# Causal mask products of an attention kernel that write 64 instead of 128 output partitions

**Profiler page.** One profiled execution on the slowest core, in us unless ns is written; L12 is line 12 of the kernel. 1 busy time (PEld: TensorE's weight loads), 2 busy tenths in 40 slices (PEclk: granted clock), 3 DMA queues, 4 the chain that ended last, 5 costly groups with the idle time before them and its releaser, 6 DMA issues.

```text
span 770.0 us, 21075 instructions
## 1 busy us (share of the span) xinstructions
PE 650.1 (84%) x7426; PEld 378.6 (49%) x7426; DVE 555.9 (72%) x1306; ACT 463.9 (60%) x862; POOL 310.8 (40%) x525
## 2 busy tenths in 40 slices
PE   2569998476559999999999999999999887479996
PEld 1259998243213443334333433343334336269996
DVE  6654443877769999999999999899999109554442
ACT  3415554372227778777777777777777774415553
POOL 5047775442222343224322443144223313057774
PEclk9859999688759999999999999999999999759999
DMA  9853311968310112012101210122010003233211
GB/s 286 216 135 104 87 54 42 223 228 277 137 52 3 51 52 53 4 50 54 52 10 44 53 52 6 49 53 52 19 36 4 5 2 110 85 95 105 85 51 39
DMA packets 61617, 59.94 MB, mean 78 GB/s; under 512 B 9241, under 2 KB 49033, under 8 KB 61516
## 3 DMA queue, kind: packets, MB, share of 16 engines
q1 hardware_dynamic: 56396, 45.74, 20.9%
q0 software_dynamic: 5120, 12.85, 5.8%
HBM read 34.74 MB, written 23.73 MB: 76 GB/s over the span
## 4 chain that ended last, share of the span: by engine, by line
PE 62%; DVE 24%; issue 4%; ACT 4%; DMA 3%; POOL 3%; POOLq 0%; SPq 0%; DVEq 0%; ACTq 0%
DVE mxb L657 14%; PE ps L826 14%; PE ps L1381 10%; PE ps L1393 9%; PE ps L783 9%; PE ps L807 6%; PE ps L777 4%; PE ps L836 2%; DVE stats L1112 2%; PE ps L750 2%; ACT arena L577 2%; POOL arena L537 1%; PE ps L1355 1%; PE ps L743 1%; PE ps L1373 1%
## 5 line engine op out<-in xcount | busy, mean ns | idle before, releaser
L657 DVE TENSOR_REDUCE mxb<-ps 128x4 f32<-128x512 f32 x576 | 357.4, 683 | 28.6 <-PE ps L783 24.9
L577 ACT ACTIVATE arena<-ps 128x1024 f32<-128x1024 f32 (+3 forms) x384 | 297.1, 816 | 94.5 <-PE ps L807 88.7
L826 PE MATMUL ps<-arena 128*32 128x256 f32 (+3 forms) x3072 | 183.1, 336 | 4.8 <-POOL arena L537 3.5
L1288 ACT ACTIVATE arena<-ps,arena 128x128 f32<-128x128 f32 x312 | 89.0, 368 | 104.5 <-PE ps L1381 104.5
L537 POOL TENSOR_SCALAR_AFFINE_SELECT arena<-arena 128x256 f32<-128x256 f32 x256 | 101.2, 405 | 122.7 <-ACT arena L577 120.1
L783 PE MATMUL ps<-arena 56*128 56x128 bf16 (+2 forms) x1280 | 115.9, 268 | 21.0 <-DVE mxb L657 18.4
L807 PE MATMUL ps<-arena 59*128 59x512 bf16 (+3 forms) x768 | 122.1, 330 | 6.4 <-ACT arena L577 3.7
L826 PEld LDWEIGHTS ps<-arena 128*32 128x32 f32 x3072 | 66.4, 108 | 83.1 <-issue 59.7
L783 PEld LDWEIGHTS ps<-arena 56*128 56x128 bf16 x1280 | 49.8, 95 | 100.3 <-DVE mxb L657 78.4
L1041 POOL DMA_INDIRECT arena<-rows_d,token x64 | 64.9, 1015 | 66.7 <-DVE token L1197 47.8
L1243 DVE SCALAR_TENSOR_TENSOR arena<-ps,arena 128x128 f32 (+1 forms) x78 | 27.4, 351 | 87.8 <-PE ps L1395 87.8
(11 more groups left out here) (153 smaller groups left out, 568.5 us busy)
## 6 DMA issues: line engine op xcount, KB each, us to landing
arena<-k_d SPq DMA_DIRECT2D x32, 224.0 KB
arena<-q_d SPq DMA_DIRECT2D x224, 32.0 KB
k_d<-arena SPq DMA_DIRECT2D x16, 384.0 KB, 3.8
rows_d<-z_sb SPq DMA_DIRECT2D x8, 544.0 KB, 5.6
q_d<-arena SPq DMA_DIRECT2D x8, 384.0 KB, 3.3
x_sb<-in_L_attn_x_dram SPq DMA_DIRECT2D x4, 512.0 KB, 5.9
w_sb<-in_L_ffn_w_dram SPq DMA_DIRECT2D x1, 2048.0 KB, 9.4
rows_d<-in_L_attn_x_dram SPq DMA_DIRECT2D x1, 2048.0 KB, 21.7
```

The costliest lines, as they stand in the source:

```text
L577: act.activation(prob[:, t % PRING, g, :, 0:n], ps[:, 2 * g:2 * g + 2, 0:n], ACT.Exp, scale=SCALE).then_inc(exp_done[g], 1)
L657: v.tensor_reduce(outs, ins, AX_X, ALU.max).then_inc(ring_free, 1)
L826: mm = pe.matmul(ps[32 * h:32 * h + 32, PV_BANK, CW - n + lo:CW - n + hi], v_aug[:, r, j, h, :], prob[:, t % PRING, h // 2, h % 2, lo:hi], ...
L1288: gelu = act.activation(hT[:, n % 2, k, :], ps[:, 2 + n % 2, k * P:(k + 1) * P], ACT.Gelu, bias=w1_now[:, n % 2, F + k:F + k + 1])
```

**Timings so far.**

| what | value |
|---|---|
| median of 3 runs | 776.31 us (774.54 to 779.79) |
| the profiled execution: time, span | 771.83 us, 770.0 us |
| mean granted TensorE clock | 0.926 |
| TensorE busy | 650.1 us (84%) |
| VectorE busy | 555.9 us (72%) |
| ScalarE busy | 463.9 us (60%) |
| maxima reduced (L657) | 576 times, 357.4 us |
| mask products (L777) | 256 times, 40.5 us |
| share of the chain that ended last: L657, L826, L783, L777 | 14%, 14%, 9%, 4% |

**Task.**

```python
att = jnp.einsum('bhqd,bhkd->bhqk', q, k) * (1.0 / np.sqrt(HD))
causal = jnp.tril(jnp.ones((Tlen, Tlen), dtype=bool))
att = jnp.where(causal[None, None], att, -jnp.inf)
att = jax.nn.softmax(att, axis=-1)
y = jnp.einsum('bhqk,bhkd->bhqd', att, v)
```

**Patch.** Each of the two mask parts writes only its own 64 output partitions, where before both parts wrote all 128 and part 1 was added to part 0. Four products of 512 columns remain for a pair of banks, and each now starts its quarter anew.

```diff
                     for part in range(2):
                         for hh in range(2):
                             rows = slice(64 * hh, 64 * hh + 64)
-                            pe.matmul(ps[:, banks[hh], :].rearrange("p (a k) -> p a k", k=P), mask_one[rows, part, :],
-                                      mask_row[rows, part:part + 1, :].broadcast_to([64, HB, P]), start=(part == 0), stop=False)
+                            queries = slice(64 * part, 64 * part + 64)
+                            pe.matmul(ps[queries, banks[hh], :].rearrange("p (a k) -> p a k", k=P), mask_one[rows, part, queries],
+                                      mask_row[rows, part:part + 1, :].broadcast_to([64, HB, P]), start=True, stop=False)
```

**Effect.** The edit saved 1.1% of the run time.

| what | before | after |
|---|---|---|
| median | 775.61 us (4 runs) | 766.88 us (765.5 to 768.66, 4 runs) |
| ratio | | 0.9889, 95% interval 0.9839 to 0.9938 |
| the profiled execution: time, span | 771.83, 770.0 us | 767.49, 765.8 us |
| mean granted TensorE clock | 0.926 | 0.925 |
| TensorE busy | 650.1 us | 643.8 us |

The change made the kernel 8.7 us, 1.1%, faster. The lines of the changed kernel lie one lower behind the mask products: L778 is the mask (L777 before), L784 the score products (L783), L808 the second scores (L807), L827 the value products (L826).

What follows compares the result with a forecast made beforehand. TensorE and VectorE, tied by the three-bank ring, were both taken as near their limit in the score loop; 64 sets times 0.21 us is 13.4 us, three quarters counted, 10 us, giving 766 us, from 761 to 774 us.

Steps and rivals of the forecast that it cites:

- the four mask products of a set run side by side: Score loop, mask products: all four quarters stream in one round of 0.22 us, where a set had two rounds.
- a set so becomes 0.21 us shorter: Score loop: each of 64 sets, 0.60 us before, shortens by about 0.21 us on the path, 13.4 us in all.
- used these products to show the overlap: Value products, 32 output columns each: sixteen would stream 2.8 us in series but are done in 0.86 us, so column parts overlap.
- three quarters of what a set gains reach the end: Score loop: some of 13.4 us returns as waits elsewhere, VectorE being at 94%; three quarters, 10 us, is counted.
- it counted 10: Whole kernel: the gain expected, 10 us, as three quarters of 64 sets times 0.21 us, 13.4 us.
- The way to the other side: Mask products: quarters sharing rows or columns run four rounds, 0.42 us more a set, 27 us, 803 us; slower by over 1%: 0.05.

Runs made afterwards that it cites:

- the second: The changed kernel run again with no edit: 766.92 us (6 runs) where the kernel before took 774.12 us (23 runs), ratio 0.989.

**Why the prediction was right, and which term of it was mis-sized.**

The prediction was 766 us, from 761 to 774, with faster by over 1% as the likeliest; the median was 766.88 us, 1.1% faster. Its mechanism is shown, its saving for one set of four mask products was twice too high, and a part of the gain came from elsewhere. That the number fits is in part luck.

**That the four mask products of a set run side by side: right.** The forecast was that products that each take a quarter of TensorE's array (64 rows by 64 columns) need one round of 0.22 us, where the products of before, each over all 128 columns, needed two. With the four products made twice over, the time from the first mask product to the next score product rose from 0.34 to 0.56 us, by one round of 0.22 us, which is also what two half-array products take alone. With the overlap taken away (part 0 over all columns again, part 1 over its own half) the kernel took 786.04 us, 1.3% slower than before the change; the set is 0.31 us longer than in the changed kernel, 0.22 for the second round and 0.10 for one more change of shape. The main cause of the gain is this overlap: two rounds of 0.22 us became one in each of 64 sets, and 0.10 us of each is left to what waits behind it.

**That a set so becomes 0.21 us shorter: mis-sized, it is 0.10 us for what waits behind it.** The step that failed is the one that took the set's 0.44 us for two rounds and let one of them go without a price. The quarter products address the array in another shape (64 rows by 64 columns) than the score products behind them (64 rows by 128 columns), and where no wait for something else covers it, a change of shape showed in these traces as about 0.11 us in which, by the starts of the products, TensorE streams nothing. Before, masks and scores had the same shape, and the scores started right behind the second round, at 0.44 us. After, they start at 0.34 us: 0.22 for the round and 0.12 for the change. The weight loads show the same: before, the weights of the first score product were loaded 0.21 us ahead of it, during the second mask round; after, their load starts with the product itself. A single round in the old shape, with the mask of half the queries left out, has the scores at 0.22 us, their weights loaded during the round, and the kernel at 763.19 us, another 3.7 us faster (measured at another time; 12.4 us below the kernel before, measured beside it). So 0.12 us of the 0.22 us that each set saved on its rounds went into the change of shape. With the quarters put behind the scores, where the way in, too, adds to the time (0.10 us), the turn of the loop (the work on one quad, four heads) is 25.19 us against 25.33 before and 25.02 in the changed kernel, and the kernel took 773.35 us, as good as before (ratio 0.9973, interval 0.994 to 1.0007). The Trainium skill names this: "Changing tiling mode (not just tile) drains the TensorE" (TensorEngine Tiling (Array Packing), Key Properties). The delays in the traces agree with it, at 0.10 to 0.12 us a change; that it is a drain no run here shows.

**This could be read from the trace before.** The value products' 192 columns cost 0.174 us a round by the difference of their forms. Sixteen of them, four at a time, are 0.70 us, but the products behind them start 0.79 us after the first (402.90 to 403.69 us in the trace before), which leaves 0.09 us for the change of shape. The prediction used these products to show the overlap and did not ask what stands at their edges.

**That three quarters of what a set gains reach the end: about right, by another way than was thought.** The prediction took off a quarter because VectorE was busy to 94%. In the traces, VectorE waits behind three of the four sets of a quad, and behind the fourth it has other work; three times 0.10 us is what the turn became shorter: 25.33 to 25.02 us, 78% of four sets' 0.40 us. So the sum should have been 64 times 0.10 us, 6.4 us, of which 5.0 us reach the end, about 771 us. In the profiles 14 turns are 4.3 us shorter, and the rest of the execution is as long as before (414.4 us in both).

**The rest, 2 to 4 us, is only partly explained.** The medians differ by 8.7 us in the first measurement and by 7.2 in the second. Among the runs of the second with a mean granted clock of 0.922 or more they differ by 5.3 us (772.1 and 766.8), about what the regular turns make; but 15 of 23 runs of the kernel before lie below that clock and are slower (776.3), and 1 of 6 of the changed kernel. A second profile of the kernel before, 776.01 us, had three turns of 26 to 27 us, in two of which TensorE waits 1.45 and 1.73 us for a transfer through DRAM, where the two profiles of the changed kernel have none above 25.70 us. With the quarters behind the scores, a profile has a wait of 2.0 us for such a transfer and the granted clock at half for 6.8 us right there; whether the slower runs of the kernel before are of this kind no profile shows. Whether the change makes such turns rarer, or the profiles of the changed kernel just have few, is left open: no run holds the transfers fixed. The prediction's number was thus met by a gain of about 5 us where it counted 10, plus one that it did not know of.

**The way to the other side** was that quarters sharing rows or columns would not overlap, at 803 us. Nothing of it was seen: one round of four quarters takes 0.22 us.

**What to carry to other kernels.**

When small products are packed into parts of TensorE's array, count the changes of shape as well as the rounds: a set of products saved its second round of 0.22 us and gave half of it back, 0.12 us, because its neighbour had another shape. Place such products next to others of the same shape, or where TensorE waits anyway: here, ahead of the scores, the way in fell into the wait for a free bank, and the kernel gained 1.1%; behind the scores both ways cost, the turn of the loop fell by 0.14 us in place of 0.31, and the medians show no gain. Count a saving only where something waits for it: VectorE waited behind three of four sets. And price a saving by when the next dependent product starts, not by how long the shortened group is: the group fell by 0.19 us, the start behind it by 0.10.

**What the runs showed of the hardware.**

- A change of the shape in which TensorE's array is addressed cost 0.10 to 0.12 us where no wait for something else covered it: from 64 x 64 quarters to 64 x 128 halves (0.12) and to 128 x 32 columns (0.12), from 64 x 128 to 64 x 64 (0.10), and twice, together 0.22, in a set of two full-width and two half-width products. Ahead of the mask products, where TensorE waited for a bank, it did not show.
- The weights of the first score product were loaded 0.21 us ahead of it, while mask products of the same shape still ran, in all 47 sets of the kernel before; behind mask products of another shape their load started under 0.01 us ahead of it, in all 47 sets of the changed kernel.
- Four products of 64 rows by 64 columns with four different moving operands, two of them on the same rows and two into the same bank on different partitions, streamed 512 columns in 0.22 us, as fast as two products of 64 rows by 128 columns.
- With a single full-width round the score products started 0.12 us sooner than in the changed kernel (0.34 to 0.22 us), and the turn fell by 0.33 us a quad, 69% of four sets' 0.48; VectorE waited behind three of the four. With the quarters twice over they started 0.22 us later (0.34 to 0.56), and the turn rose by 0.83 us, 94% of 0.88; VectorE waited behind all four.
- In one profile, with the quarters behind the scores, TensorE waited 1.98 us for a transfer through DRAM in the loop, and its granted clock was at 1.2 GHz in place of 2.4 for 6.8 us from the end of that wait on.
